# Other chunk sizes for the routing of a two-pass mixture of experts, and the tables that follow from them

### Which function is being tuned?

```python
x = x + _L0_gnn_ref(_layernorm(x), adj, nodemask, Wqk, Wv)        # attention-like weights over the nodes
x = x + _L0_ffn_ref(_layernorm(x), wg, bg, w1, w3, w2)            # 8 experts, 2 for each token
x = x + _L1_gnn_ref(_layernorm(x), adj, W1, b1, W2, b2, W3, b3)   # three graph convolutions
x = x + _L1_ffn_ref(_layernorm(x), Wg, bg, We, be)                # one of 16 experts for each graph

def _L0_ffn_ref(x, wg, bg, w1, w3, w2):
    scores = softmax(xt @ wg + bg)
    routing_weights, selected_experts = _sparsemixer_eval(scores, E)   # top 2
    comb = sum(routing_weights[:, :, None] * (selected_experts[:, :, None] == eids))
    for e in range(E):
        h = gelu(xt @ w1[e]) * (xt @ w3[e])
        out = out + comb[:, e:e + 1] * (h @ w2[e])
```

### What was edited?

The chunks have 3, 5, 4 and 4 groups, so the first list rests on 8 groups and has 57 items, and the second has 78. Stage A scatters 32 tiles instead of 28, five in each of its last four groups. Before the weights in stage F come 8, 4, 2 and 2 tiles instead of 8, 4, 4 and 4. The slots of the second chunk come one group later. The tables of a list are made by two functions, and for the second list an item's work stands between them. The order of the scatters and the norm chains is written in another form.

```diff
--- before.py
+++ after.py
@@ -40,7 +40,7 @@
 E1 = 16
 
 
-CHUNK_G = (3, 4, 5, 4)
+CHUNK_G = (3, 5, 4, 4)
 CHUNKS = len(CHUNK_G)
 CHUNK_T = tuple(GT * n for n in CHUNK_G)
 CHUNK_T0 = tuple(sum(CHUNK_T[0:i]) for i in range(CHUNKS))
@@ -389,9 +389,9 @@
 
         EARLY, CONSTS = 1, 10
         SCATTER_FROM = 7
-        UNITS = (3, 3, 3, 3, 4, 4, 4, 4, 0)
-        TILES_BEFORE_LOAD = (8, 4, 4, 4, 0, 0)
-        ROUTE_AT = (4, 8, 13)
+        UNITS = (3, 3, 2, 2, 2, 5, 5, 5, 5)
+        TILES_BEFORE_LOAD = (8, 4, 2, 2, 0, 0)
+        ROUTE_AT = (4, 9, 13)
         GATE_STEPS, EXP_AFTER = 10, 3
         blk = ctx.enter_context(nc.Block())
 
@@ -669,20 +669,15 @@
                     load_for_scatter(0)
                     load_for_scatter(1)
                 now = UNITS[g - SCATTER_FROM] if g >= SCATTER_FROM else 0
-                for u in range(now):
-                    if unit == 0:
+                first = unit
+                for unit in range(first, first + now):
+                    if unit == first + (0 if first in CHUNK_T0 else 2) and g + 2 < GROUPS:
                         rsqrt_x(g + 2)
-                        pool.wait_ge(routed, 1)
-                    elif unit == CHUNK_T0[1]:
-                        rsqrt_x(g + 2)
-                        pool.wait_ge(routed, 2)
-                    elif u == 2 and unit > CHUNK_T0[1] + 2 and g + 2 < GROUPS:
-                        rsqrt_x(g + 2)
-                    elif u == 2 and 2 < unit < CHUNK_T0[1]:
-                        rsqrt_x(g + 2)
+                    if unit in CHUNK_T0:
+                        pool.wait_ge(routed, CHUNK_T0.index(unit) + 1)
                     scatter(unit // GT, unit % GT)
-                    unit += 1
-                if not now and g + 2 < GROUPS:
+                unit = first + now
+                if g + 2 < GROUPS and now <= (0 if first in CHUNK_T0 else 2):
                     rsqrt_x(g + 2)
             for unit in range(unit, GT * FG):
                 scatter(unit // GT, unit % GT)
@@ -1533,7 +1528,7 @@
                                                ALU.logical_shift_left))
                     dve.tensor_copy(y_slot.rearrange("p t c -> p (t c)"), y_at[:, 0]).then_inc(y_placed, 1)
 
-            def items(part):
+            def items_load(part):
 
                 n, at = PART_ITEMS[part], part * FI
                 past = tile_e[:, 0:n, :]
@@ -1543,17 +1538,22 @@
                 step(dve.tensor_reduce(count, past, AX.X, ALU.add))
                 step(dve.tensor_scalar(load_of[:, at:at + n], count, float(E0 - 1), float(part * E0 + 1),
                                        ALU.min, ALU.add))
+                step(dve.tensor_scalar(n_used[:, :], n_end[0:1, :], float(at + 1), None, ALU.add))
+                step(dve.tensor_tensor(n_used[:, :], n_used[:, :], const_of(f"last{part}", 1), ALU.max))
+                step(dve.tensor_scalar(used_at[:, part * E0:(part + 1) * E0], n_used[:, :],
+                                       float(1 + at + PART_ITEMS[part]), None, ALU.min))
+
+            def items_row(part):
+
+                n, at = PART_ITEMS[part], part * FI
+                past = tile_e[:, 0:n, :]
+                count = tile_f[:, 0:n]
                 step(dve.tensor_tensor(past, past, jump[0:1, :].unsqueeze(1).to_broadcast([1, n, E0]), ALU.mult))
                 step(dve.tensor_reduce(count, past, AX.X, ALU.add))
                 step(dve.tensor_tensor(count, count, const_of("item", 1)[:, 0:n], ALU.add))
                 if part:
                     step(dve.tensor_scalar(count, count, taken[0:1, 0:1], None, ALU.add))
-                step(dve.tensor_scalar(row_of[:, at:at + n], count, float(P), None, ALU.mult))
-
-                step(dve.tensor_scalar(n_used[:, :], n_end[0:1, :], float(at + 1), None, ALU.add))
-                step(dve.tensor_tensor(n_used[:, :], n_used[:, :], const_of(f"last{part}", 1), ALU.max))
-                dve.tensor_scalar(used_at[:, part * E0:(part + 1) * E0], n_used[:, :], float(1 + at + PART_ITEMS[part]),
-                                  None, ALU.min).then_inc(tabled, 1)
+                dve.tensor_scalar(row_of[:, at:at + n], count, float(P), None, ALU.mult).then_inc(tabled, 1)
 
             route = [Route(part) for part in range(CHUNKS)]
 
@@ -1590,7 +1590,8 @@
                 if now[3]:
                     now[3].slots()
                 if g == ROUTE_AT[1] + 4:
-                    items(0)
+                    items_load(0)
+                    items_row(0)
                 dot_w(GT * g)
                 if g >= 1:
                     prob(g - 1)
@@ -1703,13 +1704,16 @@
             straight(13, 14, stage_f(True, True, True))
             second_counts()
             straight(14, 15, stage_f(True, True, True))
-            items(1)
+            items_load(1)
             straight(15, 16, stage_f(True, True, True))
+            items_row(1)
+            straight(16, 17, stage_f(True, True, True))
             y_offsets()
             for k in range(4):
-                straight(16 + k, 17 + k, stage_f(True, True, True))
+                straight(17 + k, 18 + k, stage_f(True, True, True))
                 y_slots(4 * k, 4 * k + 4)
-            looped(dve, 20, ITEMS - 1, stage_f(True, True, True))
+            straight(21, 22, stage_f(True, True, True))
+            looped(dve, 22, ITEMS - 1, stage_f(True, True, True))
             straight(ITEMS - 1, ITEMS, stage_f(True, True, True))
             straight(ITEMS, ITEMS + 1, stage_f(False, True, True))
             straight(ITEMS + 1, ITEMS + 2, stage_f(False, False, True))

```

### Where does the old version spend its time?

One profiled execution on the slowest core, in us unless ns is written; L12 is line 12 of the kernel. 1 busy time (PEld: TensorE's weight loads), 2 busy tenths in 40 slices (PEclk: granted clock), 3 DMA queues, 4 the chain that ended last, 5 costly groups with the idle time before them and its releaser, 6 DMA issues.

```text
span 1434.2 us, 28149 instructions
## 1 busy us (share of the span) xinstructions
PE 1314.6 (92%) x7190; PEld 1065.7 (74%) x7191; DVE 794.6 (55%) x2202; ACT 526.2 (37%) x1116; POOL 634.1 (44%) x777
## 2 busy tenths in 40 slices
PE   7989986997899939999999999976999999999996
PEld 4555544886788838889888888865777877777774
DVE  2688877567444414444444444443666666666664
ACT  4656544531232312332333323323433433443441
POOL 3645685455443773302320330034646646555522
PEclk9999998999999969999999999998999999999998
DMA  9657564455554648544432431122334433333312
GB/s 291 188 175 223 174 220 161 155 181 168 168 173 143 213 153 248 150 137 138 143 99 95 143 99 53 55 72 70 103 83 106 116 86 106 106 95 87 111 33 59
DMA packets 151089, 192.79 MB, mean 134 GB/s; under 512 B 31360, under 2 KB 124288, under 8 KB 151040
## 3 DMA queue, kind: packets, MB, share of 16 engines
q0 software_dynamic: 41728, 100.69, 24.5%
q1 hardware_dynamic: 109312, 91.53, 20.7%
HBM read 129.64 MB, written 62.52 MB: 134 GB/s over the span
## 4 chain that ended last, share of the span: by engine, by line
PE 52%; POOL 4%; issue 3%; DVE 2%; ACT 2%; DMA 1%; DVEq 0%; ACTq 0%; POOLq 0%; SPq 0%
PE bank L1095 25%; PE bank L1185 11%; PE bank L1223 6%; PE bank L1171 5%; PE bank L1119 3%; POOL work L729 2%; PE bank L1087 1%; POOL work L720 1%; ACT work L897 1%; PE bank L1195 1%; ACT xg L922 1%; DVE work L1729 1%; POOL rstd L581 1%; DMA work<-xs_dram 0%; PE bank L1209 0%
## 5 line engine op out<-in xcount | busy, mean ns | idle before, releaser
L861 ACT ACTIVATE hsT_hi<-bank 128x512 fp32r<-128x512 f32 x135 | 80.7, 598 | 375.6 <-PE bank L1119 375.6
L1653 DVE TENSOR_TENSOR work<-bank,work 128x512 f32<-128x512 f32 x135 | 93.3, 691 | 179.7 <-PE bank L1095 89.8
L1095 PE MATMUL bank<-w_hi,xsT_hi 128*128 x540 | 182.9, 420 | 0.0
L1185 PE MATMUL bank<-gw_sb,work 128*128 128x256 f32 x768 | 180.7, 386 | 0.9 <-ACT work L917 0.9
L1095 PE MATMUL bank<-w_lo,xsT_hi 128*128 x540 | 171.5, 400 | 0.0
L1095 PE MATMUL bank<-w_hi,xsT_lo 128*128 x540 | 169.0, 394 | 0.0
L632 POOL DMA_DIRECT2D w_hi<-in_w x48 | 35.6, 756 | 295.9 <-PE bank L1095 293.9
L1185 PEld LDWEIGHTS bank<-gw_sb,work 128*128 128x128 f32 x768 | 141.5, 191 | 18.9 <-ACT work L917 1.1
L720 POOL DMA_INDIRECT work<-ys_dram,slot_now x128 | 125.1, 977 | 47.8 <-issue 34.1
L608 POOL DMA_INDIRECT xs_dram<-xg,slot_now x128 | 126.2, 986 | 39.0 <-issue 33.1
L1223 PE MATMUL bank<-work 128*128 x512 | 137.4, 402 | 4.1 <-issue 2.7
(11 more groups left out here) (186 smaller groups left out, 2336.1 us busy)
## 6 DMA issues: line engine op xcount, KB each, us to landing
work<-in_w POOLq DMA_DIRECT2D x48, 512.0 KB, 4.9
w_hi<-in_w POOLq DMA_DIRECT2D x48, 512.0 KB, 5.7
work<-xs_dram SPq DMA_DIRECT2D x135, 128.0 KB, 2.1
ys_dram<-work SPq DMA_DIRECT2D x135, 128.0 KB, 1.7
work<-in_x SPq DMA_DIRECT2D x16, 512.0 KB, 5.2
x_dram<-work SPq DMA_DIRECT2D x16, 512.0 KB, 3.0
n_dram<-work SPq DMA_DIRECT2D x16, 512.0 KB, 3.7
xg<-n_dram POOLq DMA_DIRECT2D x16, 512.0 KB, 4.7
```

The lines of the kernel that those rows point to most:

```text
L861: act.activation(hsT_hi[:, i.slot], bank[0][:, :], ACT.Copy).then_inc(hsT_hi_ready, 1)
L1095: mm = pe.matmul(to, a[:, k * P:(k + 1) * P], w[:, ds(w_columns + k * n, n)], start=(a is hi and w is w_hi and k == 0), stop=(a is lo and ...
L1185: mm = pe.matmul(bank[2 + pair][:, j * D:(j + 1) * D], hT[:, 2 * pair + j, k], gw_sb[:, layer, k], start=(k == 0), stop=(k == KD - 1))
L1653: dve.tensor_tensor(h_sb[:, i.slot], bank[4 + i.slot][:, :], g_sb[:, i.slot], ALU.mult).then_inc(h_done, 1)
```

### How fast was the old version?

| what | value |
|---|---|
| median of 3 runs | 1437.38 us |
| the profiled execution | 1435.88 us, span 1434.2 us |
| TensorE matmul busy | 1314.6 us (92%) |
| VectorE busy | 794.6 us (55%) |
| ScalarE busy | 526.2 us (37%) |
| GpSimd busy | 634.1 us (44%) |
| mean granted TensorE clock | 0.969 |

### What did the forecast say?

TensorE was taken to wait for GpSimd's scatters at the first list's start and at the join of the lists. The terms +15, -9.7 and -2 us gave about +3 us: 1440 us predicted, range 1429 to 1451.

### Faster or slower?

Slower: a run takes 0.52% more time than it did.

The changed kernel takes 1444.79 us (median of 12 runs, 1441.19 to 1449.38) against 1438.08 us for the kernel before (median of 12, 1433.51 to 1442.22): a ratio of 1.0052, with a 95% interval of 1.0037 to 1.0067, or 5.3 to 9.6 us slower. The profiled execution has a span of 1443.5 us.

The account below looks back on a forecast made before the run.

Parts of the forecast that it names:

- The later start: End of the first stage: slots one group later and 20 tiles to scatter put TensorE's first projection some 15 us later.
- The 13: End of the first stage: the second chunk's slots are known one group later, estimated at about 13 us.
- The join: Join of the two lists: about two more items cover TensorE's idle, giving back 9.7 of 22.9 us.
- The tables: Second list's tables: making them in two pieces may give back 2 us of VectorE's delay.
- The strongest case for the other side: First list starts only 5 us late, four items cover the join, 19 us back: 1422 us; chance of faster 0.22.

### Why was the prediction right, and where its sum was short?

**The main cause: the first list starts some 16 us later, and only 8.7 us come back at the join.** The last scatter that the first list needs ended at 258.2 us instead of 233.9, and TensorE stood idle for 14.98 us before its first item. At the join of the lists the idle fell from 22.89 to 14.24 us. When the idle at the join was removed from both kernels, by scattering 12 of the last 16 tiles earlier, the kernel with the change took 1429.6 us and the one without it 1410.3: a cost of 19.3 us (some 6 more or less) with nothing to set against it at the join. The forecast was a kernel slower by 3 us (1440, range 1429 to 1451); it became slower by 6.7 us, with an interval of 5.3 to 9.6.

**The later start, forecast at 15 us: right in cause and nearly in size, in part because small errors offset each other.** The forecast was that the slots would come one group later and 20 tiles instead of 16 would wait for them. The slots' first scatter came 15.6 us later, where 13 were estimated. The 13 was called one group of 16 in 236 us, but that division gives 14.75. The 20 tiles took 64.3 us, where 66 were estimated, and the first projection came 6.65 us behind the last scatter's end (258.24 to 264.89), where 7.2 were taken; these two made up for most of the first. Executions differ by some us in their first microseconds (the second group's softmax came between 44.1 and 50.3 us in the six traces), so the start is better taken from the second group of the first layer on (VectorE's reduction for its softmax, at 45.55 us before and 44.73 after). From there to the first list's second pair of transposes it took 202.7 us before (204.1 and 203.9 in two other kernels with the old chunks) and 219.8 after (219.1 in the other one with the new chunks); the means differ by 219.5 - 203.6 = 16 us. With chunks of 4, 4, 4 and 4 groups, which also give 57 items but leave 16 tiles behind the late slots, it took 210.1 us, and the kernel 1437.0 us. So of the 16 us some 9 hang on chunks of 3 and 5 groups in place of 4 and 4. That they all come from the fifth group's four tiles is not shown, as the first chunk and the first layer's time changed as well.

Within the 16 us lies a part that was not forecast: the first layer itself took some 4.5 us more. From the second to the last softmax it took 193.4, 194.8 and 194.6 us with the old chunks, 199.2 and 198.4 with the new ones, and 195.6 with equal chunks. TensorE's waits for VectorE's dot products grew from 5.9 to 10.0 us, but they were 9.1 us with equal chunks too, where the layer was hardly longer, so they alone do not account for it. The cause stays open. It is not to be added to the 16 us: it is in them, as slots and scatters come later with the first layer.

**The join, forecast to give back 9.7 us: right in its cause, 1.1 us too much.** The wait in the traces fell by 8.65 us, and the slow matmuls of the first item behind it by 0.5 (6.53 to 6.03). The medians would allow more: moving the 12 tiles gave 29.6 us before the change and about 15 after it, a difference of 14 us between kernels whose intervals reach 2 to 5 us to each side. The argument was that most of the added items go to experts ahead of the point where the last loads start, so that the loads and the scatters behind them move back as well. They started 46.6 us later: the delay of the list, six of the eight items, and some 1 us lost inside the list. What the prediction did not say, and a run shows, is that the wait never came from too few items as such. GpSimd had been idle for 14.25 us just ahead of the last loads, and before the change the move of 12 tiles into such gaps removed the whole idle with 49 items: 1410.3 us against 1439.9.

**The tables, forecast to give 2 us: the gain came, but the start of the list lost more.** In the kernel before, the two-piece tables alone gave 1434.9 us against 1439.9, which is 3.3 to 8.4 us less by the interval and more than the forecast; the trace shows 2.5 us of it. In the changed kernel TensorE's wait for VectorE behind the second list's tables fell from 2.88 to 0.30 us. Yet the whole stretch from the list's start to the join took 301.8 us for 57 items against 261.9 for 49, which is 39.9 us more where 8 items need 38.8. Its first items lost more than that. From the second to the fourth pair of transposes it took 16.1 us (264.57 to 280.68) instead of 12.5 (248.24 to 260.77), 3.6 us more. From there to the join the eight added items cost 36.3 us (285.7 against 249.4), 2.5 under 38.8, which is about what the tables saved. Of the 3.6 us, 2.05 passed before the third item's transposes, which waited 3.00 us for their rows against 0.35 before. The other 1.5 passed in the third item itself: its matmuls ran at a granted clock of 0.82 and 0.75 (272 to 276 and 276 to 280 us), where it was 1.00 from 252 us on before.

SyncE asks for the third item's rows only behind the store of the last group's normed rows. The changed kernel's timeline shows the loads of rows, the norm between its two stores, and GpSimd's load of rows for the next scatters:

```profile
260.70 1.54 SPq L477 DMA_DIRECT2D work<-xs_dram  x2
...
261.75 0.20 POOL L585 TENSOR_TENSOR shift<-shift,cst 128x4 f32<-128x4 f32 x1
...
262.28 0.43 SPq L429 DMA_DIRECT2D x_dram<-work  x1
...
262.76 5.18 SPq L433 DMA_DIRECT2D n_dram<-work  x2
...
265.46 2.08 ACT L793 ACTIVATE work<-work,shift,rstd 128x256 f32<-128x256 f32 x4 [1.49 <-DMA x_dram<-work]
...
267.34 0.82 POOL L597 DMA_DIRECT2D xg<-n_dram  x1
...
268.74 7.10 SPq L477 DMA_DIRECT2D work<-xs_dram  x3
```

GpSimd computes the last norm chain behind its last scatter, but the chain was not what came last. It ended at 261.95 us, and ScalarE, which norms the rows in place, waited until the store issued at 262.28 had landed. That store stands in SyncE's queue behind the first two loads of rows, and so behind the last scatter. The third load went out at 268.74 us, 4.2 us behind the second pair of transposes; before, it was 4.7 (252.97). So its issue was not relatively later. It is its landing that took longer: TensorE could go on 5.5 us behind the issue (274.22), where it was 2.9 before (255.84). The store of the normed rows just ahead took 6.3 us to land instead of 3.0, and GpSimd's load of 512 KB went out at 267.34 us, ahead of the third load of rows, where before it came behind it (255.08). The other traces go the same way: 5.7 and 5.1 us from issue to transposes in the two other kernels that start late, with GpSimd's load ahead, and 2.9 us in the two others with the old chunks, with it behind. That these transfers hold each other up is a likely reading; no run tries it apart.

**The sum.** The forecast had +15 us for the start, -9.7 for the join and -2 for the tables. The traces have +16 for the start, +1.1 for the list between its start and the join (301.8 - 261.9 = 39.9 us more, where eight items need 38.8) and -8.65 for the join. From the join to the end of stage F the changed kernel needed 39.3 us less than the one before, with eight items fewer, which is 0.5 us more than 8 x 4.85 = 38.8, and as much as the slow matmuls behind the join became shorter. That makes 16 + 1.1 - 8.65 - 0.5, about 8 us, against 6.7 measured. The step that was mis-sized is the stretch between start and join, taken as unchanged but for the tables: it cost 3 us more than the sum had, because the first items behind the idle lost 3.6 us.

**The strongest case for the other side**, that GpSimd would catch up at 5 tiles a group and that four items would cover the join (1422 us), failed in both halves. GpSimd was behind with its 40 scatters by 11 us when the first layer's last matmul came (258.2 against 247.3 us), and two items, not four, stood where they could cover the join.

### What carries over to other kernels?

When a list of work is lengthened to cover a wait, count only the items between the last event that releases the awaited job and the wait. Items ahead of that event move both alike. Look first at whether the awaited job can run earlier, in gaps of its own engine. Here GpSimd had idled from 9 to 18 us ahead of each load in the first list, and moving 12 tiles into two of these gaps made the kernel 29.6 us faster; the longer list took only 8.7 us off the wait. And a list that starts on more input starts later: price that start by the engine that delivers the input (here 40 scatters and the norm chains between them, 64.3 us), in the same sum.

### What did the runs show of the hardware that was not expected?

**Two VectorE operations on 128x128 elements took 2.3 us instead of 0.3 while GpSimd subtracted.** The timeline of the changed kernel:

```profile
365.94 7.07 POOL L639 TENSOR_TENSOR w_lo<-work,w_hi 128x1024 fp32r<-128x1024 f32 x3 [2.61 <-issue]
...
366.73 1.68 DVE L1521 TENSOR_SCALAR y_at<-slot_f,y_from,y_add 128x128 f32<-128x128 f32 x1
368.44 2.37 DVE L1522 TENSOR_TENSOR y_at<-y_at 128x128 f32<-128x128 f32 x1
370.85 2.25 DVE L1521 TENSOR_SCALAR y_at<-slot_f,y_from,y_add 128x128 f32<-128x128 f32 x1
373.12 0.29 DVE L1522 TENSOR_TENSOR y_at<-y_at 128x128 f32<-128x128 f32 x1
373.45 0.34 DVE L1521 TENSOR_SCALAR y_at<-slot_f,y_from,y_add 128x128 f32<-128x128 f32 x1
...
375.77 1.22 PE L1090 MATMUL bank<-w_hi,hsT_hi 128*128 x4 [5.82 <-DVE hsT_lo L1647]
```

The first three of these operations of VectorE took 6.30 us in all. Once GpSimd's three subtractions had ended at 373.0 us, the same two kinds took 0.34 and 0.29 us each. The second and the third last about as long as one subtraction each (2.385 us in the mean). TensorE waited 5.82 us for it. TensorE's wait at this work was there before the change (6.30 us), and stayed with the tables in two pieces (5.38 us) and with equal chunks (5.97 us), as the work and the subtractions moved together. The Trainium skill, SBUF — State Buffer, section "Who interferes with whom", states that a VectorE instruction with two SBUF inputs contends with a GpSimd instruction that reads SBUF, and that the shared ports are an exclusive lock. This trace agrees, with 2.37 against 0.29 us for the one with two inputs.

**Idle costs TensorE more than its length.** After the 14.24 us at the join the next 24 matmuls took 6.03 us, and after 22.89 us they took 6.53, where 24 take 4.2 us in the steady part. From the chains of work that ended last (start, us), the first row of the kernel before, the others of the changed one:

```profile
533.72 6.53 PE bank L1095 x24
```

```profile
581.32 6.03 PE bank L1090 x24
588.00 4.19 PE bank L1090 x24
```

The granted clock from 522 to 530 us was 0.50 in the kernel before, the 1.2 GHz level, and 1.00 again from 546 us. With the idle removed by the move of 12 tiles the clock stayed at 1.00 from 505 to 545 us.

**From the end of a scatter's issue to the load that waits for it.** Between the end of the last scatter's issue and the first load of rows lie 2.5 us, 258.24 to 260.70 us in the changed kernel and 250.85 to 253.33 with equal chunks. From the start of the issue it is 3.4 us in both. The Trainium skill, DMA: Bandwidth & Descriptors, section "Anatomy of one DMA — SWDGE (gpsimd) path", gives a fixed cost of about 2.0 us, most of it completion, for a DMA issued from GpSimd. The two traces agree to within half a microsecond if one counts from the end of the issue, and not if one counts from its start.
